# A graph attention kernel with the scores of two units side by side on the partitions

**Profile.** How to read it: one execution, slowest core, us unless ns; L and a number is a source line. 1 busy time by engine, 2 the same in 40 slices (tenths; PEclk the granted TensorE clock), 3 DMA queues, 4 the chain that set the end, 5 groups by cost and what they waited for, 6 DMA issues and landing times. The chain is left out here.

```text
span 3186.6 us, 87535 instructions
## 1 busy us (share of the span) xinstructions
PE 2458.3 (77%) x29581; PEld 1603.2 (50%) x29581; DVE 1438.1 (45%) x5714; ACT 1377.3 (43%) x3472; POOL 1539.2 (48%) x1664
## 2 busy tenths in 40 slices
PE   4678787878787787777758788777787788878775
PEld 2345555555555555555534455555455555545554
DVE  7334444444444444444543444444444443444444
ACT  4234444444444444444533444444444444444444
POOL 5655454554545454455225544455554454454440
PEclk7798999899989999999958998999999888899887
DMA  5443444444434444444224333343333333343330
GB/s 145 144 110 103 108 109 110 110 109 105 114 108 110 112 109 109 109 113 112 57 81 114 109 103 102 103 111 102 106 109 103 103 106 103 105 110 102 103 101 10
DMA packets 236833, 334.02 MB, mean 105 GB/s; under 512 B 51010, under 2 KB 160490, under 8 KB 236394
## 3 DMA queue, kind: packets, MB, share of 16 engines
q0 software_dynamic: 75072, 208.30, 24.9%
q1 hardware_dynamic: 161322, 120.16, 13.2%
HBM read 308.02 MB, written 20.25 MB: 103 GB/s over the span
## 5 line engine op out<-in xcount | busy, mean ns | idle before, releaser
L984 POOL DMA_INDIRECT rows<-table,src_t x1564 | 1488.2, 952 | 1449.6 <-PE psum L1111 1065.2
L1206 ACT ACTIVATE lz<-psum 128x512 f32<-128x512 f32 x782 | 467.1, 597 | 1632.3 <-DMA table<-row 543.2
L1092 PE MATMUL psum<-lz,att_w 128*32 128x128 f32 x6256 | 525.5, 307 | 315.2 <-issue 279.9
L1108 PE MATMUL psum<-ident,rows 128*128 128x128 f32 x3128 | 572.6, 308 | 71.6 <-issue 36.8
L1434 DVE SCALAR_TENSOR_TENSOR acc<-acc,keep,psum 128x129 f32 x782 | 273.3, 349 | 537.1 <-remote 322.4
L1108 PEld LDWEIGHTS psum<-ident,rows 128*128 128x128 f32 x3128 | 377.4, 154 | 258.2 <-issue 219.2
L1092 PEld LDWEIGHTS psum<-lz,att_w 128*32 128x32 f32 x6256 | 198.9, 113 | 491.9 <-issue 406.2
L1083 PE MATMUL psum<-ident,rows 128*32 128x128 f32 x6256 | 409.7, 302 | 35.1 <-issue 33.5
L1181 PE MATMUL psum<-rows,wgt 128*32 128x129 f32 x6256 | 317.2, 287 | 145.2 <-issue 98.8
L1330 DVE TENSOR_SCALAR oh<-relb,win_col,less 128x256 bf16<-128x256 int16 x782 | 247.6, 362 | 237.0 <-PE psum L1092 82.1
L1111 PE MATMUL psum<-oh,xrw 96*128 96x256 bf16 x1564 | 335.3, 297 | 6.6 <-DVE acc L1434 4.1
(11 more groups left out here) (256 smaller groups left out, 2169.5 us busy)
## 6 DMA issues: line engine op xcount, KB each, us to landing
xrw<-xr_split SPq DMA_DIRECT2D x782, 48.0 KB
relb<-rel_d SPq DMA_DIRECT2D x194, 192.0 KB
rows<-table,src_t POOLq DMA_INDIRECT x1564
relb<-cyc_d SPq DMA_DIRECT2D x194, 64.0 KB
xr_split<-split SPq DMA_DIRECT2D x50, 192.0 KB, 1.9
table<-row SPq DMA_DIRECT2D x50, 130.0 KB, 2.1
x_mid<-x SPq DMA_DIRECT2D x25, 64.0 KB
xo<-x_mid SPq DMA_DIRECT2D x25, 64.0 KB
```

The costliest lines, as they stand in the source:

```text
L984: pool.indirect_dma_start(rows[:, u % ROWS, t, :, :].rearrange("p h c -> p (h c)"), None, s["tables"][layer][0:NP, :], bass.IndirectOffset ...
L1092: m = pe.matmul(out[o:o + W, :], w["att_w"][:, h * W:h * W + W], lz[:, u % M, h * UE + t * P:h * UE + t * P + P], start=False, stop=True, ...
L1108: pe.matmul(z[:, o:o + P], rows[:, u % ROWS, t, h, 0:D], s["ident"][:, :], is_transpose=True, start=(h == 0 and t == 0), stop=False, skip_ ...
L1206: act.activation(lz[:, u % M, :], ps[u % M][:, :], ACT.Relu).then_inc(lz_ready, 1)
```

**Starting point.**

- time, median of 3 (lowest to highest): 3252.38 us (3250.22 to 3263.53)
- span of the profiled execution: 3186.6 us
- TensorE matmuls: busy, instructions: 2458.3 us (77%), 29581
- TensorE weight loads: busy, instructions: 1603.2 us (50%), 29581
- VectorE: busy, instructions: 1438.1 us (45%), 5714
- ScalarE: busy, instructions: 1377.3 us (43%), 3472
- GpSimd: busy, instructions: 1539.2 us (48%), 1664
- bytes moved by DMA: 334.02 MB, mean 105 GB/s

**Reference program.**

```python
h = _layer_norm(x, ln1_g[i], ln1_b[i])
xl = (h @ Wl + bl).reshape(n, HEADS, DIM);  xr = (h @ Wr + br).reshape(n, HEADS, DIM)
e = jax.nn.leaky_relu(xl[src] + xr[dst], 0.2)
score = jnp.einsum('ehd,hd->eh', e, att)
smax = jax.ops.segment_max(score, dst, num_segments=n)
ex = jnp.exp(score - smax[dst])
denom = jax.ops.segment_sum(ex, dst, num_segments=n)
alpha = ex / (denom[dst] + 1e-16)
out = jax.ops.segment_sum(xl[src] * alpha[..., None], dst, num_segments=n)
x = x + (out.reshape(n, HEADS * DIM) + gat_b) @ proj_W + proj_b
h = _layer_norm(x, ln2_g[i], ln2_b[i])
x = x + (gelu(h @ W1 + b1) @ W2 + b2)
```

**Modification.** The scores of a step lie together in one bank as unit, head and node on 128 partitions by the unit's 256 edges. The linear part is first laid out by a ScalarE copy (`lin`), and two products against the identity put it into the bank for both units; mask and attention products then cover 256 edges each. The minimum is taken over all edges of a unit at once, one exponential covers the step, and it comes a step later; the stages behind it and the node work move one step back with it. The units of a step and of its later stages are now the same two.

```diff
--- before.py
+++ after.py
@@ -57,7 +57,7 @@
-assert NT % UT == 0 and N * UE == 8 * E and RING * 8 == P and K == 2 and RING % M == 0
+assert NT % UT == 0 and N * UE == 8 * E and RING * 8 == P and K == 2 and RING % M == 0 and ROWS % M == 0 and NU % M == 1
 
 
 def gnn(nc, x, src, dst, ln1_g, ln1_b, Wl, bl, Wr, br, att, gat_b, proj_W, proj_b, ln2_g, ln2_b, W1, b1,
@@ -781,21 +781,15 @@
     return [u for u in range(w * M, w * M + M) if 0 <= u < NU]
 
 
-def behind(w):
-
-
-    return [u for u in range(w * M - 1, w * M + M - 1) if 0 <= u < NU]
-
-
-def behind_of(u):
-
-    return (u + 1) // M
+def step_of(u):
+
+    return u // M
 
 
 def node_step(t):
 
 
-    return min(behind_of(t * TILE + 20), NO - 1) + 9
+    return min(step_of(t * TILE + 20), NO - 1) + 10
 
 
 def edge_pass(nc, sb, sem, ps, wts, s, layer):
@@ -808,10 +802,10 @@
     oh_ready = sem("oh_ready")
     z_ready = sem("z_ready")
     lz_ready = sem("lz_ready")
+    lin_ready = sem("lin_ready")
     score_ready = sem("score_ready")
     held = sem("held")
     low_ready = sem("low_ready")
-    low2_ready = sem("low2_ready")
     both_ready = sem("both_ready")
     run_ready = sem("run_ready")
     next_ready = sem("next_ready")
@@ -880,19 +874,18 @@
         row_out = [sem(f"row_out{i}") for i in range(2)]
         split_out = [sem(f"split_out{i}") for i in range(2)]
 
-    rows = sb("rows", [P, ROWS, K, H, RC], F32)
+    rows = sb("rows", [P, ROWS // M, K, M, H, RC], F32)
+    lin = sb("lin", [P, 2, K, M * HW], F32)
     relb = sb("relb", [P, RING, UE], I16)
     oh = sb("oh", [P, 3 * M, UE], BF16)
     xrw = sb("xrw", [3 * W, 4 * M, HD], BF16)
     lz = sb("lz", [P, M, H * UE], F32)
-    hold_s = sb("hold_s", [P, 4 * M, P], F32)
+    hold_s = sb("hold_s", [P, 4, UE], F32)
     low = sb("low", [P, M], F32)
-    low2 = sb("low2", [HW, M], F32)
-    both = sb("both", [HW, M], F32)
     nxt = sb("nxt", [HW, M], F32)
-    peak = sb("peak", [P, 4 * M], F32)
-    ex = sb("ex", [P, 2 * M, P], F32)
-    wgt = sb("wgt", [P, 2 * M, K * HW], F32)
+    peak = sb("peak", [P, 4], F32)
+    ex = sb("ex", [P, 2, UE], F32)
+    wgt = sb("wgt", [P, 2, K, M * HW], F32)
     hop = sb("hop", [1, NU], F32)
     ci = sb("ci", [1, 1], I32)
     cf = sb("cf", [1, 1], F32)
@@ -939,7 +932,6 @@
         rest = two("rest", [HD])
         split = two("split", [3, HD], BF16)
 
-    STEPS = NO + 7
     END = node_step(NT - 1) + 19
 
     def scores(g):
@@ -972,6 +964,10 @@
     def place(u):
 
         return u % (4 * M)
+
+    def ring(u):
+
+        return u // M % (ROWS // M)
 
     with nc.Block() as block:
         @block.gpsimd
@@ -981,7 +977,7 @@
                     pool.wait_ge(z_ready, u - 3 * M + 1)
                 for t in range(K):
                     c = u * K + t
-                    pool.indirect_dma_start(rows[:, u % ROWS, t, :, :].rearrange("p h c -> p (h c)"), None,
+                    pool.indirect_dma_start(rows[:, ring(u), t, u % M, :, :].rearrange("p h c -> p (h c)"), None,
                                             s["tables"][layer][0:NP, :],
                                             bass.IndirectOffsetOnAxis(ap=s["src_t"][:, c // P, c % P:c % P + 1], axis=0)
                                             ).then_inc(rows_in[u % ROWS], 16)
@@ -1074,24 +1070,22 @@
             def score(u):
 
                 g = u // M
-                out = scores(g)[:, u % M * P:u % M * P + P]
+                at = u % M * HW
+                out = scores(g)
                 if u % M == 0:
+                    n = len(of_step(g)) * HW
                     hold(pe, held, g - 1)
-                for t in range(K):
-                    for h in range(H):
-                        o = t * HW + h * W
-                        pe.matmul(out[o:o + W, :], rows[:, u % ROWS, t, h, D + 1:RC].to_broadcast([P, W]), s["ident"][:, :],
-                                  start=True, stop=False, skip_group_check=True)
-                for t in range(K):
-                    pe.matmul(out[t * HW:t * HW + HW, :], s["mask_w"][:, :], oh[:, u % (3 * M), t * P:t * P + P],
-                              start=False, stop=False, skip_group_check=True)
+                    pe.wait_ge(lin_ready, g + 1)
+                    for t in range(K):
+                        pe.matmul(out[0:n, t * P:t * P + P], lin[:, g % 2, t, 0:n], s["ident"][:, :],
+                                  start=(t == 0), stop=False, skip_group_check=True)
+                pe.matmul(out[at:at + HW, 0:UE], s["mask_w"][:, :], oh[:, u % (3 * M), :],
+                          start=False, stop=False, skip_group_check=True)
                 pe.wait_ge(lz_ready, u + 1)
-                for t in range(K):
-                    for h in range(H):
-                        o = t * HW + h * W
-                        m = pe.matmul(out[o:o + W, :], w["att_w"][:, h * W:h * W + W],
-                                      lz[:, u % M, h * UE + t * P:h * UE + t * P + P], start=False,
-                                      stop=True, skip_group_check=True)
+                for h in range(H):
+                    o = at + h * W
+                    m = pe.matmul(out[o:o + W, 0:UE], w["att_w"][:, h * W:h * W + W],
+                                  lz[:, u % M, h * UE:h * UE + UE], start=False, stop=True, skip_group_check=True)
                 if u == of_step(g)[-1]:
                     m.then_inc(score_ready, 1)
 
@@ -1105,7 +1099,7 @@
                 for h in range(H):
                     for t in range(K):
                         o = h * UE + t * P
-                        pe.matmul(z[:, o:o + P], rows[:, u % ROWS, t, h, 0:D], s["ident"][:, :], is_transpose=True,
+                        pe.matmul(z[:, o:o + P], rows[:, ring(u), t, u % M, h, 0:D], s["ident"][:, :], is_transpose=True,
                                   start=(h == 0 and t == 0), stop=False, skip_group_check=True)
                 for h in range(H):
                     m = pe.matmul(z[:, h * UE:h * UE + UE], xrw[:, place(u), h * D:h * D + D], oh[0:3 * W, u % (3 * M), :],
@@ -1165,21 +1159,22 @@
                         m = pe.matmul(bank(t)[:, 0:D], ge[t % 2][:, c, :], w["w2"][:, c, :], start=(c == 0),
                                       stop=(c == MLP // P - 1))
                     m.then_inc(down_ready, 1)
-                old = behind(i - 6)
+                old = of_step(i - 7)
                 if old:
-                    pe.wait_ge(wgt_ready, i - 5)
-                    if i - 6 < TAIL:
-                        hold(pe, added, i - 6)
+                    pe.wait_ge(wgt_ready, i - 6)
+                    if i - 7 < TAIL:
+                        hold(pe, added, i - 7)
                     else:
                         pe.wait_ge(lz_ready, NU)
-                        hold(pe, added, i - 7)
+                        hold(pe, added, i - 8)
                     for u in old:
-                        c = (u + 1) % M * (D + 1)
+                        c = u % M * (D + 1)
                         for t in range(K):
                             for h in range(H):
                                 o = t * HW + h * W
-                                m = pe.matmul(sum_bank(i - 6)[o:o + W, c:c + D + 1], wgt[:, (u + 1) % (2 * M), o:o + W],
-                                              rows[:, u % ROWS, t, h, 0:D + 1], start=True, stop=True)
+                                q = u % M * HW + h * W
+                                m = pe.matmul(sum_bank(i - 7)[o:o + W, c:c + D + 1], wgt[:, (i - 7) % 2, t, q:q + W],
+                                              rows[:, ring(u), t, u % M, h, 0:D + 1], start=True, stop=True)
                     m.then_inc(sums_ready, 1)
                 for j in range(M):
                     if (i - 1) * M + j in of_step(i - 1):
@@ -1188,13 +1183,12 @@
                         node_work(i)
                     if i * M + j in of_step(i):
                         project(i * M + j)
-                    old = behind(i - 4)
-                    if j == 0 and old:
-                        pe.wait_ge(ex_ready, i - 3)
-                        hold(pe, wgt_ready, i - 4)
-                        for u in old:
-                            c = (u + 1) % M * P
-                            m = pe.transpose(ps[4][:, c:c + P], ex[:, (u + 1) % (2 * M), :], s["ident"][:, :])
+                    if j == 0 and of_step(i - 5):
+                        pe.wait_ge(ex_ready, i - 4)
+                        hold(pe, wgt_ready, i - 5)
+                        for t in range(K):
+                            m = pe.transpose(ps[4][:, t * P:t * P + P], ex[:, (i - 5) % 2, t * P:t * P + P],
+                                             s["ident"][:, :])
                         m.then_inc(ex_turned, 1)
 
         @block.scalar
@@ -1209,13 +1203,10 @@
                 new = of_step(i - 1)
                 if new:
                     relu(new[0])
-                old = behind(i - 5)
-                if old:
-                    act.wait_ge(ex_turned, i - 4)
```

(80 more changed lines are left out.)

**Effect.** The edit saved 12.2% of the run time.

| | before | after |
|---|---|---|
| time, median (lowest to highest) | 3252.69 us (3250.22 to 3263.53) | 2856.5 us (2853.18 to 2859.33) |
| ratio, 95% interval | | 0.8778 (0.8756 to 0.8801) |
| span of the profiled execution | 3186.6 us | 2852.5 us |
| TensorE matmuls | 29581 | 20985 |
| matmuls in one step | 75 | 53 |

The last four rows are worked out from the two traces, over steps 25 to 180 of each layer, as the mean of both layers; a step is the time from one running minimum (VectorE's scan) to the next. The forecast was 3180 us, the range ended at 3050.

The account below looks back on a forecast made before the run. TensorE was taken as the bound, its instruction stream running dry once a step. Gaps -0.55, array +0.4 and shorter chains -0.05 gave -0.2 us a step, -78 us over 392 steps, plus about 10: 3180 us, range 3050 to 3300.

Parts of the forecast that it names:

- TensorE's instruction stream runs dry once a step: TensorE, steady stretch: most of its 1.5 us idle per 7.6 us step has no visible releaser, read as missing instructions.
- The dry gaps shrink with the instructions, 0.55 us a step: TensorE: matmuls fall from about 75 to 53 a step; gaps shrinking by 29% save 0.45 us, taken as 0.55.
- The array costs 0.4 us a step more: TensorE's array: attention products on two column groups add 0.4 us a step, masks 0.1, linear part saves 0.1.
- -0.2 us a step: Whole step: net of smaller gaps, added array work and shorter VectorE and ScalarE work; -78 us over 392 steps.
- The exponential no longer waits for a fresh maximum: ScalarE's exponential: claimed free of that wait; with VectorE's and ScalarE's other changes, 0.05 us less a step.
- The two extra steps: Pipeline ends: two more pipeline steps were expected to give back about 10 us.
- the gaps are set by something else in each step and stay: TensorE: strongest way to slower, gaps unchanged while the half-used array costs 0.4 us a step; slower had chance 0.25.
- The 3320 us given for this way: Whole kernel, way to slower: about 3400 us at worst, 3320 with the shorter VectorE and ScalarE chains counted.
- 0.05 us a step: VectorE and ScalarE: saving expected from one VectorE operation fewer, no exponential wait, and one exponential swapped for a copy.

**Why the prediction was right in its direction and wrong in its size.**

**The main cause.** The change is faster because TensorE has 53 instead of 75 matmuls a step, each with a weight load. While GpSimd works on the four gathers of a step, new instructions reach TensorE slowly: it starts 104 matmuls and weight loads in that time, of the 150 of a step, and stands still in between until 0.95 us after the last gather. With 22 one-column matmuls added back to the new kernel, which take 0.25 us a step by themselves, it took 3298.6 us instead of 2856.5. With the linear part alone changed in the old kernel, 12 matmuls a step fewer and no less work in the array, it took 7.4% less time. With half of the gathers taken off GpSimd (plain transfers of the same size in their place) the old kernel's idle time on TensorE fell from 1.55 to 0.45 us a step, and the change was worth 3.2% instead of 12.2%.

**"TensorE's instruction stream runs dry once a step": right.** The gaps in the middle of groups without a wait were read rightly as a matter of instructions: 22 more of them in the new kernel brought 0.37 us a step of idle time back. Why it is once a step was in the same trace and not looked for: the last gap ends 0.95 us after the end of GpSimd's fourth gather, in 8 of 10 steps within 0.04 us.

**"The dry gaps shrink with the instructions, 0.55 us a step": right way, too small.** Idle time fell from 1.55 to 0.92 us a step, 0.63. It leaves out part of the loss, as the trace counts a matmul as busy for up to 0.3 us from its start, also where the next one is late. From the start of the last matmul before a pause to the start of the one behind it, a step spent 2.34 us before and 1.50 after, 0.84 less.

**"The array costs 0.4 us a step more": right for the score part, with one piece left out.** Start to start the score part went from 1.79 to 2.22 us, 0.43 more. Most of it is the attention products, which now use two of four column groups: 0.56 us a unit instead of 0.36. Left out were the 16 products of weights and gathered rows ahead of the score part: where no gap falls among them they took 0.46 us up to the narrow linear products, and take 0.58 up to the full-width one.

**The step that failed is the sum, "-0.2 us a step": it has no term for the clock.** The period fell by 0.84 us. Before, TensorE's clock stood at 1.2 instead of 2.4 GHz for 1.18 us of every 7.57 us step (granted clock 0.93 in the steady stretch), after for 0.19 us (0.99). Work done at the lower level takes twice as long (the transposes of the kernel before follow each other in 214 ns there, in 109 at the upper one), so 0.99 us less at it is worth up to 0.49 us a step, more than twice the whole sum that was forecast. Next to it the dry gaps were sized too small, 0.55 for 0.84. Gaps -0.84, score part +0.43, the products ahead of it +0.11 and clock -0.49 make -0.79 of the 0.84 us measured. The spells at the lower clock came with the idle time between bursts of work: 1.15 to 1.20 us a step in the kernels with 1.22 to 1.55 us idle, 0.14 to 0.22 in those with 0.92 to 0.96. That the clock is a consequence of the gaps, and not their cause, fits the old kernel with half of the gathers, which lost most of its gaps and with them the lower clock (1.18 to 0.14 us with 75 matmuls still in the step); it was not tested by itself.

**"The exponential no longer waits for a fresh maximum": wrong.** It still waits for the scan of the same step, because the second unit's minimum needs the unit after it (83.4 us of idle time for VectorE's maximum over the run after, 82.9 before). The exponential's lines, before and after (busy us, mean ns, idle us before it and what ended it):

```profile
L1290 ACT ACTIVATE ex<-hold_s,peak 128x128 f32<-128x128 f32 x782 | 274.7, 405 | 84.7 <-DVE peak L1363 82.9
L1280 ACT ACTIVATE ex<-hold_s,peak 128x256 f32<-128x256 f32 x392 | 201.5, 514 | 149.3 <-DVE peak L1358 83.4
```

Nor does a later step help: moving the exponential and all behind it by one step, alone, in the old kernel gave a ratio of 1.0007. The two extra steps were priced at 10 us; the tails of the two traces differ by 2.5 us.

**The way to slower, "the gaps are set by something else in each step and stay": half right.** Something else does set when they come, the gathers, but how long they are depends on how many instructions a step needs meanwhile. What passes in a burst of gathers is no fixed number: 100 to 114 matmuls and weight loads in the median in the kernels with 125 to 150 in a step, 89 in the kernel after with 107, where most steps still have a gap. The 3320 us given for this way don't follow from the prediction's terms either: 0.05 us a step takes 20 us off its 3400, not 80.

**The linear part** is the larger share of the gain: put alone into the old kernel, where it takes 12 of the 22 matmuls out, it gave 7.4% (3185 to 2954 us), in spite of one more copy on ScalarE.

**What stays open** is by which path the gathers hold TensorE's instructions back. The transfers' load is not it: 51 MB more on the same transfer engines changed nothing (0.8782 against 0.8780). Instructions arrive by transfers of 16384 bytes, 240 before and 175 after; the trace has 17,196 instructions fewer, which makes 62 bytes an instruction. The Trainium skill says under "Runtime: NRT & Kernel Launch", Instruction fetch mechanics, that each engine's sequencer fetches its own instructions in blocks of 16 KiB and that this is mostly hidden. The block size agrees with the packets here, and no gap is seen to end with a block: in the kernel before such a packet takes about 1 us and one comes in 1.6 steps, while the gaps come once a step and end 5.7 us after the last packet had landed, in the median. What else in a gather holds the instructions back is not shown, and no gather was replaced without also changing who issues it and which rows it brings.

**What to carry to other kernels.**

Where TensorE stops in the middle of a group that waits for nothing, lay GpSimd's gathers beside it before pricing anything: if the gaps end at a fixed time after them, a TensorE instruction can cost far more than its issue time (here 22 of them 1.18 us a step against 0.25), and a product of full width that replaces many narrow ones can be worth more than its columns say, even where the array then works longer. Price the array's side by the column groups in use: narrow products that lose half of theirs took 0.56 us instead of 0.36, and undoing the linear part alone in the new kernel cost 5.6% with only 0.04 us a step more of idle time. Take gathers off GpSimd where the rows allow it. And give TensorE's clock a term of its own whenever a change alters how long TensorE stands still.

**What the runs showed of the hardware that was not expected.**

- TensorE's last gap of a step ends 0.95 us after GpSimd's last gather, and between a first gather and that moment TensorE starts 104 matmuls and weight loads in the kernel before, 114 in the one with 22 added, 100 and 104 in those with the linear part alone or undone, and 89 in the kernel after, in the median. In such a gap single instructions come 0.7 us apart (1210.97, 1211.67, 1212.39 us in the kernel with 22 added).
- Two gathers a step fewer on GpSimd, the same bytes by plain transfers instead, took 28% off the old kernel's time (ratio 0.7226), with the TensorE matmuls unchanged. Its period fell by 2.10 us; idle time gave 1.10 of them and the clock up to 0.52. Counted from start to start across the pauses, the loss fell from 2.34 to 0.65 us a step.
- 12 matmuls of one column with their weight loads, in 32-column groups, take 0.15 us. The gather's instruction on GpSimd takes 0.95 us and the next one starts 0.30 us later.
